# Taking out VectorE's unused semaphore increments and waits that other waits imply, in a four-layer graph network

**Profile.** How to read it: one execution, slowest core, us unless ns; L and a number is a source line. 1 busy time by engine, 2 the same in 40 slices (tenths; PEclk the granted TensorE clock), 3 DMA queues, 4 the chain that set the end, 5 groups by cost and what they waited for, 6 DMA issues and landing times.

```text
span 274.9 us, 5540 instructions; the slowest of 8 cores (271.8 to 274.9 us)
## 1 busy us (share of the span) xinstructions
PE 255.4 (93%) x1830; PEld 220.9 (80%) x1830; DVE 199.4 (73%) x646; ACT 182.4 (66%) x479; POOL 83.5 (30%) x152
## 2 busy tenths in 40 slices
PE   7899899999998999999999899899899999999983
PEld 6798788878887988898897697789778898776863
DVE  2957832658988897977895749786778877787562
ACT  3587947676968699658836735464487649989550
POOL 2162543002222404450466535496433300000000
PEclk9999959999999999999999999999999999999999
DMA  6993000000000000000000000008750049610002
GB/s 154 282 311 100 0 0 2 0 2 1 0 2 0 1 5 0 0 2 0 1 2 0 0 2 1 1 2 188 154 117 1 4 106 208 149 41 4 32 6 79
DMA packets 10707, 13.49 MB, mean 49 GB/s; under 512 B 1169, under 2 KB 7350, under 8 KB 10678
## 3 DMA queue, kind: packets, MB, share of 16 engines
q1 hardware_dynamic: 10630, 13.12, 18.9%
q10 hardware_dynamic: 48, 0.01, 0.0%
HBM read 5.79 MB, written 1.05 MB: 25 GB/s over the span
## 4 chain that ended last, share of the span: by engine, by line
PE 52%; DVE 17%; ACT 14%; issue 9%; DVEq 4%; POOL 2%; POOLq 1%; ACTq 0%
PE bankA L1433 9%; PE bankB L1433 7%; PE bankB L1520 6%; ACT PLAIN L940 5%; PE bankA L1536 3%; PE bankB L1662 3%; PE bankA L1533 3%; PE bankB L1533 3%; ACT HN L909 2%; DVE LG L1180 2%; PE bankB L1623 2%; PE bankA L1641 2%; DVE LG L1171 2%; PE bankA L1555 1%; DVE PLAIN L1141 1%
## 5 line engine op out<-in xcount | busy, mean ns | idle before, releaser
L835 POOL TENSOR_TENSOR STACKS<-EL,STACKS 128x256 fp32r<-128x256 f32 x24 | 18.2, 782 | 69.3 <-ACT STACKS L987 69.3
L940 ACT ACTIVATE PLAIN<-LG,NMX 128x256 f32<-128x256 f32 x48 | 23.9, 503 | 5.6 <-DVE NMX L1180 5.5
L1180 DVE CUSTOM_DVE_ANT_0 LG<-LG,LK 128x256 f32<-128x256 f32 x48 | 22.5, 508 | 4.6 <-ACT LK L932 4.1
L909 ACT ACTIVATE HN<-PLAIN,NMR,RS 128x256 f32<-128x256 f32 x32 | 17.4, 594 | 8.7 <-POOL NMR L804 8.7
L932 ACT ACTIVATE LK<-LG 128x512 f32<-128x512 f32 x24 | 15.0, 628 | 9.0 <-DVE LG L1171 8.9
L1520 PE MATMUL bankB<-ident,PR 128*128 128x128 f32 x128 | 18.6, 277 | 1.6 <-DVE SMX L1320 1.4
L954 ACT ACTIVATE PR<-LG,SMX 128x256 f32<-128x256 f32 x32 | 15.9, 500 | 5.6 <-PE bankB L1520 5.2
L802 POOL TENSOR_TENSOR RS<-VE,minus_half 128x2 f32<-128x2 f32 x20 | 14.5, 724 | 15.7 <-DVE NM L1133 13.0
L966 ACT ACTIVATE PT<-bankB 128x512 f32<-128x512 f32 x32 | 18.6, 585 | 0.9 <-PE bankB L1520 0.8
L1536 PE MATMUL bankA<-UNDER,PT 128*128 128x256 f32 x64 | 17.4, 419 | 0.5 <-ACT PT L966 0.5
L1520 PEld LDWEIGHTS bankB<-ident,PR 128*128 128x128 f32 x128 | 14.0, 140 | 4.6 <-issue 3.9
(11 more groups left out here) (248 smaller groups left out, 816.0 us busy)
## 6 DMA issues: line engine op xcount, KB each, us to landing
STACKS<-PARTS SPq DMA_DIRECT2D x48, 128.0 KB, 2.5
PLAIN<-in_x SPq DMA_DIRECT2D x4, 256.0 KB, 5.2
UNDER<-in_L_gnn_W_heads SPq DMA_DIRECT2D x4, 256.0 KB, 8.2
UNDER<-in_L_gnn_W_out SPq DMA_DIRECT2D x1, 1024.0 KB, 10.2
out_dram<-UNDER SPq DMA_DIRECT2D x4, 256.0 KB, 2.4
UNDER<-in_L_gnn_W SPq DMA_DIRECT2D x1, 512.0 KB, 9.0
UNDER<-in_L_gnn_W SPq DMA_DIRECT2D x1, 256.0 KB, 4.2
LK<-in_adj SPq DMA_DIRECT2D x1, 256.0 KB, 6.5
```

The costliest lines, as they stand in the source:

```text
L909: ins = act.activation(HN[s][:, t, :], src[s][:, t, :], f, bias=NMR[s][:, t:t + 1], scale=RS[s][:, t:t + 1])
L940: ins = act.activation(PR[s][:, t, :], LG[s][:, t, :], ACT.Exp, bias=NMX[s][:, t:t + 1], scale=-1.0, accum_out=SUM[g % 2][s][:, t:t + 1])
L1180: ins = dve.tensor_tensor_reduce(out=LG[s][:, t, :], in0=LG[s][:, t, :], in1=LK[s][:, t, :], scale=-SLOPE[g], scalar=3.0e38, op0=ALU.add, ...
```

**Old kernel.**

- median of 3 runs: 276.27 us (275.7 to 277.18)
- profiled execution: 276.73 us
- its span, slowest core (core 5): 274.9 us
- spans of the 8 cores: 271.8 to 274.9 us
- PE busy: 255.4 us (93%)
- VectorE (DVE) busy: 199.4 us (73%)
- ScalarE (ACT) busy: 182.4 us (66%)
- GpSimd (POOL) busy: 83.5 us (30%)

**Computes.**

```python
h = relu(layernorm(x)); x = x + L0(h)      # 1 attention round
h = relu(layernorm(x)); x = x + L1(h)      # 4 heads, 1 output round, ffn, layernorm
h = relu(layernorm(x)); x = x + L2(h)      # deg * (h Wi + b) + adj (h Wj)
h = relu(layernorm(x)); x = x + L3(h)      # 8-head attention

# one round of L0 and L1
e = f1[:, None] + f2[None, :]
e = where(e > 0, e, slope * e)
e = where(adj > 0, e, masked)
out = softmax(e, axis=-1) @ Wh

# L3
scores = where(adj == 0, -inf, (q @ k.T) * scale)
out = softmax(scores, axis=-1) @ v
```

**Change tried.** The semaphore `reducing` goes, and with it the increment that stood between the wait and the first fused operation of each `logit` and each `smax`: 24 and 32 instructions of VectorE. Three kinds of waits go as well: `smax` no longer waits for `prob_up` (24 steps), `dst` of rounds 2 to 4 no longer waits for `taken` (12 steps, TensorE), and `score` from unit 2 on no longer waits for `smax_up` (24 steps, TensorE). In each case another wait of the step, or of an earlier step of the same engine, holds only after the one taken out. The order of the steps on each engine is the same.

```diff
-        reducing = sem("reducing")
...
                 def logit(s, g):
 
                     dve.wait_ge(leak_up[s], g + 1)
-                    dve.sem_inc(reducing, 1)
                     for t in range(T):
                         ins = dve.tensor_tensor_reduce(out=LG[s][:, t, :], in0=LG[s][:, t, :], in1=LK[s][:, t, :],
...
                 def smax(s, h):
 
                     dve.wait_ge(score_up[s], h + 1)
-                    if h >= 2:
-                        dve.wait_ge(prob_up[s], GATS + h - 1)
-                    dve.sem_inc(reducing, 1)
                     for o in range(PAIR):
...
                 def dst(s, g):
 
-                    pe.wait_ge(taken[s], (T_SD0 if g == 0 else T_SD5 if g == 5 else T_SD1))
+                    if g in (0, 1, 5):
+                        pe.wait_ge(taken[s], (T_SD0 if g == 0 else T_SD5 if g == 5 else T_SD1))
                     if g == 1:
...
                     if h == 0:
                         pe.wait_ge(first_in[s], 16 * PUTS)
-                    else:
-                        pe.wait_ge(smax_up[s], h)
+                    elif h == 1:
+                        pe.wait_ge(smax_up[s], 1)
                     if h == H3 // 2:
                         pe.wait_ge(second_in[s], 16 * PUTS)
```

**Estimate beforehand.** The prediction took the kernel as bound by a chain from engine to engine, mostly through TensorE. Five starts at 0.15 us, with TensorE's waits at nothing, gave 276.27 - 0.8 = about 275.5 us, range 273.7 to 277.1.

**After the run.** The edit saved 0.7% of the run time.

| | before | after |
|---|---|---|
| median | 276.27 us (275.52 to 277.18, 7 runs) | 274.38 us (273.44 to 275.26, 7 runs) |
| ratio, with 95% interval | | 0.993 (0.9905 to 0.9955) |
| profiled execution | 276.73 us | 274.41 us |
| its span, slowest core (core 5 in both) | 274.9 us | 272.6 us |

The account below looks back on a forecast made before the run.

Parts of the forecast that it names:

- The price of one start: VectorE's fused maximum after idling: starts 0.18 us after its releaser against 0.03 us elsewhere; the increment was taken to cost 0.15 us.
- The sum of the starts: Fused maximum on VectorE: five late starts put on the chain that sets the end, 5 x 0.15 = 0.75 us gained.
- within 0.5%: Whole kernel: time stays within 0.5% of 276.27 us, given a chance of 0.54.
- the "faster" that came: Whole kernel: faster by over 0.5%, given a chance of 0.34.
- the 13 starts: Fused maximum with VectorE idle ahead and a named releaser: 5 in attention rounds, 8 in `smax`; at most 2.0 us gained.
- The share of one line in the chain (2%): Fused maximum of the attention rounds: only 2% of the chain that ended last, against 52% for PE.
- a busy TensorE (93%): TensorE over the whole span: busy for 93% of it, so little idle time to give back.
- TensorE's waits at nothing: The 36 waits removed from TensorE: already satisfied earlier, the wait that ends last stays, so priced at nothing.
- the little that the prediction allowed for at the weight loads of `score`: TensorE's weight loads: 2.7 us of "issue" idle over ten starts, from which a little gain might come.
- The way to the other side: Fused maximum: delay belongs to the operation and grows under a direct wait, another 0.15 us at 13 starts, about 278.2 us; slower 0.12.

**Why the size of the forecast missed.**

**The main cause.** The kernel became 1.9 us faster (ratio 0.993, 0.9905 to 0.9955), for the most part because the fused maximum carries its own wait again. Before, the wait stood together with the increment on a semaphore instruction of its own, and the operation started 0.18 us after the work that it waited for (0.20 us in the last layer, where most of these instructions held a second wait as well); after, it starts 0.03 to 0.04 us after it. With all 56 increments put back ahead of the wait the kernel took 274.47 us, the time of the changed kernel. With no increment but the wait on an instruction of its own it took 275.22 us, between the two, and the operation started 0.14 us late. VectorE's part alone, with TensorE's waits as before, gave 273.74 us.

**The price of one start was right, its owner only in part.** The prediction took 0.15 us for a start, from 0.18 us ahead of the fused maximum against 0.03 us ahead of another operation, and called it the price of the increment behind the wait. The gap did fall by 0.14 to 0.15 us in the attention rounds, and by 0.17 us in the last layer, whose second wait the prediction did not price. But a wait standing apart costs 0.14 us of delay even without an increment, against 0.03 to 0.04 us when the operation carries it, so about 0.10 us of the price is the wait's place and 0.04 us the increment on the same instruction. An increment that stands ahead of the wait costs nothing that the times show.

**The sum of the starts was too small, and this is the step that failed.** The prediction put five of the starts for which VectorE had been waiting on the path that sets the end, at 0.15 us each, 0.75 us. The trace shows 1.6 us gained up to the last fused maximum: on the profiled core its last start moved from 261.43 to 259.85 us, 0.6 us of it ahead of the last layer and 1.0 us within it. Taking off 0.2 us for TensorE's waits leaves about 1.4 us for VectorE, or nine starts at 0.15 us (an estimate from these numbers). The forecast of 275.5 us, 0.8 us of gain, was therefore less than half of the 1.9 us measured, and "within 0.5%" was given a better chance than the "faster" that came.

The sum left three things out. The price was 0.17 us and not 0.15 for most starts of the last layer. Beside the 13 starts with a named releaser, four for which the view of the waits names no releaser ("issue") came sooner too, one of them with a gap of 0.14 us instead of 0.27. And the number of starts on the path was assumed, where the chain that ended last could have been followed start by start: before the change it holds six of these late starts, four of the 13 and two of the four. Their gaps fell by 0.11 to 0.2 us each, about 0.9 us together (an estimate from the timelines). Which starts gave the other 0.5 us of VectorE's part is not shown. So it is not shown either that most of the 13 reached the end; that 1.9 us comes close to the 2.0 us that all 13 would have given is a coincidence, as 0.2 us are TensorE's and 0.3 us of the medians lie outside this stretch of the trace. The share of one line in the chain (2%) and a busy TensorE (93%) were poor reasons to discount the count: a late start is spent in the gap before the operation, which no line's busy share holds.

**TensorE's waits at nothing: right as far as the times can tell, 0.2 us short by the trace.** With these waits alone taken out the kernel took 276.25 us, ratio 0.9982 (0.9956 to 1.0007), and with VectorE's part alone 273.74 us. In the trace they are worth 0.2 us in the last layer, on each of the eight cores (65.6 against 65.8 us). That fits the little that the prediction allowed for at the weight loads of `score`: their idle time for which the view names no releaser was 2.7 us in 10 starts, and with these waits alone taken out 1.0 us in 4, with 0.9 us in 3 more that have a named one.

**The way to the other side did not come.** The prediction's case for 278.2 us was that the delay belongs to the fused operation and grows when that operation carries the wait itself. The opposite was measured: carrying the wait is what brings the start to 0.03 to 0.04 us.

**What stays open.** The 1.6 us of the trace lie within the interval of the ratio (1.2 to 2.6 us of 276.27); the other 0.3 us of the medians isn't assigned. In the two profiles compared, the slowest store of core 5 landed after 2.9 us before and 2.2 us after, but with TensorE's waits alone taken out, and VectorE as before, it landed in 2.2 us too, and with VectorE's part alone in 2.5 us, so this difference isn't put down to the change. What `smax`'s wait for `prob_up` cost by itself was not tried.

**What to carry to other kernels.**

Put no increment and no second wait between the wait that ends last and the operation that it guards: here each such start came 0.14 us (wait apart) to 0.18 us (wait apart, with an increment) after its releaser, and 0.20 us with a second wait too, where 0.03 to 0.04 us is possible. When two waits are needed, the one that ends last should be the one that the operation carries; this follows from these starts, but no run tried two waits in both orders. To price such a change, count every start at which the engine had been idle, also those without a named releaser, take the price for each form of the wait, and look up in the chain that ended last which of them lie on it. Here that would have given about 0.9 us, nearer to the 1.4 us of VectorE's part than 0.75 us and still short of it.

**What the runs showed of the hardware.**

An ordinary VectorE operation with a wait apart pays less than the fused maximum. In the chain of waits of the kernel before, TensorE's product ends at 240.05 us, the separate wait (L1334) is taken at 240.08, and the multiplication behind it starts at 240.15:

```profile
238.16 1.89 PE bankB L1662 x8
240.06 0.03 issue
240.08 0.02 DVEq L1334
240.10 0.04 issue
240.15 0.23 DVE UNDER L1335
```

That is 0.10 us, of which 0.04 us lie between the end of the wait and the start of the operation, while the fused maximum started 0.14 us after its releaser with a wait apart and no increment, 0.08 us of it behind the end of the wait (0.13 us with the increment). That the operation following a semaphore instruction matters to the price was not expected; what in the fused operation makes the difference was not tried.
